# A four-layer graph kernel on one core: first tiles multiplied whole, weights taken from the maxima, two transfers and one addition moved to other queues and engines

## The chip, the core and the metric

The kernel runs on one core of one Trainium2 chip. The metric is the time of one execution in microseconds (us), the median of several; lower is better. Before the change the median of three runs is 1739.96 us (1731.03 to 1744.2).

## What is computed

The input is `x` (4096 nodes by 128 features) and a dense matrix `adj` (4096 by 4096). Four layers follow, each with a residual: `x = x + layer(relu(layernorm(x)))`. The host hands the kernel `adj` and its transpose.

```python
def layer0(x, adj):                       # hyperbolic layer
    res = proj(tanh(norm(mx) / norm(x) * artanh(norm(x))) * mx / norm(mx))   # mx = x @ weight.T
    xt  = logmap0(proj(mobius_add(res, proj(expmap0(bias)))))
    return proj(expmap0(relu(logmap0(proj(expmap0(adj @ xt))))))
layer1: silu(adj @ (silu(adj @ x @ W + b)) @ W + b)
layer2: adj/rowsum @ x @ W_in + adj.T/rowsum @ x @ W_out
def layer3(x, A):                         # d = 1/sqrt(rowsum)
    z  = leaky_relu(d * (A @ (d * x)) @ W1 + b1)
    d2 = |z_i|^2 + |z_j|^2 - 2 z @ z.T
    S  = exp(-sqrt(d2) / 2), only the 4 largest of each row kept
    A2 = S + A;   d2 = 1/sqrt(rowsum(A2))
    return d2 * (A2 @ (d2 * x)) @ W2 + b2
```

## The kernel before the change

The product of the matrix with the features is done in 14 sweeps (`SWEEPS`, index `s`), two for each product, one for each half of 2048 columns. A sweep runs over 32 tiles `t` of 128 x 2048 numbers (1 MB). In the first twelve sweeps a tile is loaded by SyncE's queue (SP) into one of four buffers (`raw`) or, for five tiles that stay, into `kept`; ScalarE writes its leading part (`hi_part`), VectorE the rest (`lo_part`), and TensorE does three products of 4 matmuls each, 12 in all. Tiles named in `WHOLE[s]` skip `lo_part` and are multiplied in one product of 4 full fp32 matmuls. The loops over t from 16 on are hardware loops; what comes before them is written out.

Every engine runs its own program in order and waits on counters: `v_step`, `a_step`, `p_step` count the named steps of VectorE, ScalarE and TensorE in `STEPS`; `hi_ready`, `lo_ready`, `tile_done`, `zz_done`, `zz_out`, `ranked`, `gp` count the items of their kind.

- **Entry** (`enter()` on VectorE and ScalarE). The layer norm of two halves of `x`, a turn and a product with the first weight on TensorE, sums of squares (`mx_sq`, on ScalarE; `hh` and `hh_sum`, on VectorE), the norm of the bias (`bias_point`, between the two `mx_sq`), then some 70 small operations of VectorE on 128 x 32 numbers (`h_...` to `c_out`, with `artanh` twice), which ask ScalarE for square roots, logarithms and a tanh. Last come 32 scaled copies of the bias (`cb`, ScalarE) and 32 combinations (`out0`, `out1`, VectorE), which are the first operand. In between stand `hi_part` and `lo_part` of the first tiles. Sweep 0 begins when `out0` is there, and its first tile needs the split of the operand, which stands behind `out1` on VectorE.
- **Embed and distances.** After sweep 11 TensorE multiplies the embed weight, VectorE makes `z` in four quarters (`embed_quarter`), TensorE turns them (`turn`), ScalarE and VectorE split the turned columns (`make_zT`), and the squares of z's rows go to a row `sq_row` by a transfer of SP (`spread_squares`, counted by `sq_in`). Then for 32 blocks `k`: TensorE makes 4 pieces of distances (`distances(k, c)`: per bank three products of z and one of ones with `sq_row`), ScalarE moves each piece out (`leave`), VectorE takes the 8 largest and their places (`rank`: MAX8 and FIND_INDEX8). Three buffers hold distances; one of them (k mod 3 = 2) lies in `raw` slots 2 and 3. From block 10 on TensorE also multiplies 16 tiles of sweep 12 (`whole`).
- **Weights and rows.** For each group of 4 blocks ScalarE makes weights from the maxima (`weigh`, `root`), VectorE inverts (`invert`), GpSimd scales the rows (`settle`), and SP stores them to memory (`store_rows`). After all eight groups GpSimd gathers 128 times 128 rows by index; ScalarE scales them (`scale_near`), VectorE sums them (`sum_near`), and TensorE adds the sums in (`near_quarter`) while it multiplies the rest of sweeps 12 and 13.
- **End** (`fold_out`). For each half ScalarE copies the sums to `yT`, TensorE multiplies the last weight in four quarters (`mix_quarter`), VectorE adds the bias to the residual (`biased`) and then the scaled products (`out0` to `out3`), and SP stores.

SP's order in the tail: loads of sweep 12 in slots 0 and 1, row stores as they come, then the two loads into slots 2 and 3 (which wait for all 32 ranks), the last row store, and the other loads.

## Time and profile before

| what | us |
|---|---|
| median of three runs | 1739.96 |
| profiled execution | 1734.91 |
| its span | 1733.1 |
| entry, to the first product of sweep 0 | 77.3 |
| sweeps 0 to 11 | 77.3 to 1226 |
| embed, to the first MAX8 | 1226 to 1250.6 |
| distances and ranks | 1250.6 to 1547 |
| from the last rank to the first gather | 1547 to 1556.9 |
| gathers beside the last tiles, end | 1556.9 to 1733.1 |

TensorE is busy 1624.4 us (94%), VectorE 1368.5 (79%), ScalarE 1125.3 (65%), GpSimd 150.2 (9%). Times count from the start of the span. A row of a timeline reads: start, busy time, engine, line, operation, what it writes and reads, how many were merged, and in brackets how long the engine stood idle just before and what ended that. "Busy" TensorE matmuls overlap each other, so prices of products are taken from distances between starts.

### The profile page before, as it was taken

To read this page: it belongs to the slowest core of one execution; us is meant where nothing else is said; L and a number is where in the kernel's file an instruction comes from. 1 tells how busy PE (TensorE), PEld (TensorE's weight loads), DVE (VectorE), ACT (ScalarE), POOL (GpSimd) and SP (SyncE) were. 2 spreads that over 40 slices of the span, in tenths; PEclk is the share of its full clock that TensorE was granted. 3 is DMA by queue.
4 is the path that set the end of the run, shared out by engine and by line. 5 is a ranking of instruction groups with operands and counts; after the bars stand their busy time and mean duration, and the time that the engine had idled before them with its cause. 6 is when DMAs were issued, how large, how long until landed. Compare 5 with 4: busy or idle time off the path is not lost.

```text
span 1733.1 us, 19442 instructions
## 1 busy us (share of the span) xinstructions
PE 1624.4 (94%) x6714; PEld 1204.0 (69%) x6714; DVE 1368.5 (79%) x1168; ACT 1125.3 (65%) x1301; POOL 150.2 (9%) x200
## 2 busy tenths in 40 slices
PE   2299999999999999999999999999899999989998
PEld 2178677677878777778777787877676777744454
DVE  7788888888888888888888889887699999861132
ACT  6677977776777778877777677766565555532222
POOL 0000000000000000000000000000000100017775
PEclk9599999999999999999999999999899999999999
DMA  5199796898989798999888897979101221249887
GB/s 187 54 352 385 276 371 257 314 340 333 352 300 376 285 382 311 366 329 379 326 326 332 313 370 262 383 275 336 71 1 31 73 73 55 79 141 372 314 305 232
DMA packets 76301, 460.02 MB, mean 265 GB/s; under 512 B 9344, under 2 KB 19008, under 8 KB 22080
## 3 DMA queue, kind: packets, MB, share of 16 engines
q1 hardware_dynamic: 72128, 450.62, 70.5%
q0 software_dynamic: 4096, 8.40, 1.5%
q8 instruction: 45, 0.74, 0.2%
q14 instruction: 32, 0.26, 0.0%
HBM read 454.75 MB, written 4.19 MB: 265 GB/s over the span
## 4 chain that ended last, share of the span: by engine, by line
PE 65%; DVE 13%; ACT 6%; POOL 6%; DMA 5%; issue 4%; SPq 0%; POOLq 0%; ACTq 0%; DVEq 0%
PE ps L1322 49%; POOL operand L1195 6%; DVE lo L881 4%; PE ps L1260 3%; PE ps L1248 3%; PE ps L1250 3%; PE ps L1209 2%; PE ps L1249 2%; DMA raw<-adj_t 2%; PE ps L1251 2%; DVE sm L1102 2%; DVE sm L1100 2%; ACT hi L650 2%; DMA operand<-rows,sm 1%; ACT operand L568 1%
## 5 line engine op out<-in xcount | busy, mean ns | idle before, releaser
L881 DVE TENSOR_TENSOR lo<-raw,hi 128x2048 fp32r<-128x2048 f32 x349 | 798.4, 2290 | 149.6 <-PE ps L1322 108.6
L1322 PE MATMUL ps<-hi,split_x 128*128 128x512 f32 x2928 | 728.9, 391 | 0.0
L1322 PEld LDWEIGHTS ps<-hi,split_x 128*128 128x128 f32 x2928 | 552.0, 189 | 119.9
L650 ACT CAST hi<-raw 128x2048 fp32r<-128x2048 f32 x230 | 437.7, 1913 | 161.5 <-DMA raw<-adj_t 142.5
L1322 PE MATMUL ps<-lo,split_x 128*128 128x512 f32 x1464 | 412.8, 404 | 68.2 <-DVE split_x L1130 45.4
L1322 PEld LDWEIGHTS ps<-lo,split_x 128*128 128x128 f32 x1464 | 259.3, 189 | 163.8 <-issue 56.8
L647 ACT ACTIVATE hi<-raw 128x2048 fp32r<-128x2048 f32 x123 | 235.7, 1917 | 66.8 <-DMA raw<-adj 35.4
L1260 PE MATMUL ps<-raw,operand 128*128 128x512 f32 x472 | 210.2, 600 | 4.6 <-DMA raw<-adj_t 4.6
L1260 PEld LDWEIGHTS ps<-raw,operand 128*128 128x128 f32 x472 | 90.1, 193 | 111.3 <-issue 107.0
L1195 POOL DMA_INDIRECT operand<-rows,sm x128 | 124.2, 971 | 42.1 <-issue 37.2
L1174 POOL TENSOR_TENSOR pairs<-near_w 128x8 f32<-128x8 f32 x8 | 1.6, 202 | 1441.5 <-ACT near_w L723 1441.5
L1086 DVE TENSOR_TENSOR operand<-operand 128x256 f32<-128x256 f32 x32 | 13.6, 426 | 141.8 <-ACT operand L711 136.9
L711 ACT ACTIVATE operand<-operand,near_w 128x128 f32<-128x128 f32 x128 | 40.9, 390 | 128.2 <-DMA operand<-rows,sm 128.2
L1248 PE MATMUL ps<-hi 128*128 128x512 f32 x256 | 108.7, 425 | 6.2 <-DMA lo<-sq_part 3.4
L1250 PE MATMUL ps<-hi 128*128 128x512 f32 x256 | 102.3, 400 | 0.0
L1249 PE MATMUL ps<-hi 128*128 128x512 f32 x256 | 101.2, 395 | 0.0
L1251 PE MATMUL ps<-lo,two_rows 128*128 128x512 f32 x256 | 100.3, 392 | 0.0
L737 ACT ACTIVATE operand<-ps,neg_sq 128x1024 f32<-128x1024 f32 x44 | 48.9, 1116 | 47.0 <-PE ps L1251 44.5
L737 ACT ACTIVATE work<-ps,neg_sq 128x1024 f32<-128x1024 f32 x44 | 48.7, 1114 | 44.5 <-PE ps L1251 44.4
L737 ACT ACTIVATE raw<-ps,neg_sq 128x1024 f32<-128x1024 f32 x40 | 44.6, 1116 | 40.0 <-PE ps L1251 39.9
L1130 DVE TENSOR_TENSOR split_x<-operand,split_x 128x512 fp32r<-128x512 f32 x96 | 65.7, 685 | 0.3
L1248 PEld LDWEIGHTS ps<-hi 128*128 128x128 f32 x256 | 48.6, 190 | 24.0 <-issue 7.3
(212 smaller groups left out, 1270.5 us busy)
## 6 DMA issues: line engine op xcount, KB each, us to landing
raw<-adj_t SPq DMA_DIRECT2D x354, 1024.0 KB, 5.1
raw<-adj SPq DMA_DIRECT2D x64, 1024.0 KB, 5.0
kept<-adj_t SPq DMA_DIRECT2D x5, 1024.0 KB, 7.5
rows<-operand SPq DMA_DIRECT2D x8, 256.0 KB, 5.8
operand<-rows,sm POOLq DMA_INDIRECT x128, 4.9
out<-res SPq DMA_DIRECT2D x8, 256.0 KB, 4.5
weight_ident<-eye SPq DMA_DIRECT2D x1, 64.0 KB, 7.3
weight_ball<-w_ball_t SPq DMA_DIRECT2D x1, 64.0 KB, 4.1
```

What stands on the lines that cost most here:

```text
L647: nc.scalar.activation(hi[:, n % HI, :], tile, ACT.Identity, accum_out=sums[:, half, bass.ds(t + BODY * i, 1)]).then_inc(hi_ready, 1)
L650: nc.scalar.copy(hi[:, n % HI, :], tile).then_inc(hi_ready, 1)
L737: nc.scalar.activation(dist[k % DISTS][:, c * 2 * BANK:(c + 1) * 2 * BANK], pair(n).rearrange("p b n -> p (b n)"), ACT.Identity, bias=neg_ ...
L881: nc.vector.tensor_tensor(lo[:, n % LO, :], loaded(s, t), hi[:, n_hi % HI, :].bitcast(F32), ALU.subtract).then_inc(lo_ready, 1)
L1130: nc.vector.tensor_tensor(split_x[:, n % 2, :, 1, :], operand[src][:, bass.ds(GROUP * g + BODY * i, GROUP), :], split_x[:, n % 2, :, 0, :] ...
L1195: nc.gpsimd.indirect_dma_start(near_rows[:, k % NEAR, t, :], None, rows_dram, bass.IndirectOffsetOnAxis(ap=top_at[:, k, t:t + 1], axis=0)) ...
L1248: nc.tensor.matmul(bank, z_lo, zT[:, 0, cols], start=True, stop=False)
L1249: nc.tensor.matmul(bank, z_hi, zT[:, 1, cols], start=False, stop=False)
L1250: nc.tensor.matmul(bank, z_hi, zT[:, 0, cols], start=False, stop=False)
L1251: ins = nc.tensor.matmul(bank, two_rows[:], sq_row[:, cols], start=False, stop=True)
L1260: ins = nc.tensor.matmul(ps[:, 4 * half + b, :], operand[src][:, t, :], loaded(s, t)[:, b * BANK:(b + 1) * BANK], start=(t == 0), stop=Tru ...
L1322: ins = nc.tensor.matmul(ps[:, 4 * half + b, :], w, tile[:, b * BANK:(b + 1) * BANK], start=(t == 0 and j == 0), stop=True, skip_group_che ...
```

## The change

What it does, part by part:

1. `WHOLE[0]` gets tiles 0 to 3, so that they need no `lo_part` and no split of the operand, only `out0`; the two `lo_part` calls inside `enter()` go, and the loads into their buffers wait for `tile_done` instead of `lo_ready`.
2. In the entry `bias_point` moves to the very start, behind a transfer of its own (`ball_in`) that is issued first; TensorE starts on `mix_in` (two weights) rather than on all 11 constants; the second `hh` sum moves from VectorE to ScalarE (`hh1`); `artanh` takes two logarithms of ScalarE (`logs`) and a subtraction in place of a division and its neighbours; `cb` counts by quarters, and two `hi_part` move.
3. In embed VectorE finishes all four quarters of z before `make_zT`; TensorE's first two `distances` stand between the turns; for block 0 the product with `sq_row` is split off into `first_squares`, so that only it waits for the transfer.
4. The last two early loads (slots 2 and 3) wait for block 29, the last that lies there, and stand ahead of the store of group 6; the store of group 7 is issued by ScalarE's queue.
5. `weigh` waits for the last MAX8 of its group and no longer for the last FIND_INDEX8.
6. The bias of the end is added by GpSimd after groups 0 and 1 (`add_bias`), and VectorE's two `biased` steps go.

```diff
-WHOLE = [(), (1, 8, 9, 10), ...
+WHOLE = [(0, 1, 2, 3), (1, 8, 9, 10), ...
...
+            sp.dma_start(ball_bias[:], every_row(b_ball)).then_inc(ball_in, 16)
             for h in range(2):
                 sp.dma_start(half_of(res, h), ...).then_inc(x_in[h], 16)
...
                 if s_ < LAST and last_slot[s, t] >= 2:
-                    sp.wait_ge(ranked, 2 * NK)
+                    sp.wait_ge(ranked, 2 * last_in_raw + 2)
...
-            for g in range(n_early // 4, NG - 1):
+            for g in range(n_early // 4, NG - 2):
                 store_rows(g)
             for at_ in loads[n_early + 2:n_early + 4]:
                 load_last(*at_)
-            store_rows(NG - 1)
+            store_rows(NG - 2)
...
+            def logs(u, pre):
+                nc.scalar.activation(w(18), u, ACT.Ln, bias=1.0)
+                did(0, pre + "ln", nc.scalar.activation(w(19), u, ACT.Ln, bias=1.0, scale=-1.0))
...  # enter() of ScalarE
+                bias_point()
                 for h in range(2):
                     wait(act, "v", 0, f"vareps{h}")
...
                     if h == 1:
-                        bias_point()
+                        for _ in square_sums(0, "hh1", by_tile(sink(2)), half_of(rows, 1), half_of(w(9), 1)):
+                            pass
...
-                wait(act, "v", 0, "m_ratio")
-                did(0, "m_ln", nc.scalar.activation(w(19), w(18), ACT.Ln))
+                wait(act, "v", 0, "m_clip")
+                logs(w(14), "m_")
+                hi_part(0, 2)
                 wait(act, "v", 0, "c_out")
...
-                act.wait_ge(ranked, 2 * GROUP * (g + 1))
+                act.wait_ge(ranked, 2 * GROUP * (g + 1) - 1)
...
             weigh(NG - 1)
             root(NG - 1)
+            act.wait_ge(gp, len(GP) * NG)
+            nc.scalar.dma_start(rows_view[:, group_rows(NG - 1), :], ...).then_inc(rows_out[NG - 1], 16)
...  # artanh of VectorE
-                did(e, pre + "plus", nc.vector.tensor_scalar(w(15), u, 1.0, None, ALU.add))
-                did(e, pre + "minus", nc.vector.tensor_scalar(w(16), u, -1.0, 1.0, ALU.mult, ALU.add))
-                did(e, pre + "inv", nc.vector.reciprocal(w(17), w(16)))
-                did(e, pre + "ratio", nc.vector.tensor_tensor(w(18), w(15), w(17), ALU.mult))
...
+                did(e, pre + "logs", nc.vector.tensor_tensor(w(19), w(18), w(19), ALU.subtract))
...  # enter() of VectorE
-                lo_part(0, 0)
                 wait(dve, "a", 0, "m_norm")
...
-                lo_part(0, 1)
                 for h in range(2):
-                    wait(dve, "a", 0, f"cb{h}")
                     for k in range(HK):
+                        if k % QUARTER == 0:
+                            wait(dve, "a", 0, f"cb_{k // QUARTER}{h}")
...  # fold_out of VectorE
-                did(e, "biased", nc.vector.tensor_tensor(half_of(res, e % 2), half_of(res, e % 2),
-                                                         per_feature(bias["last"]), ALU.add))
...  # embed on VectorE
                         embed_quarter(s + 1, q)
-                        if q == 2:
-                            dve.wait_ge(tile_done, NK * s)
-                        if q >= 2:
-                            make_zT(q - 1, quarter_cols(q - 2))
-                    make_zT(3, quarter_cols(2))
-                    make_zT(4, quarter_cols(3))
+                    dve.wait_ge(tile_done, NK * s)
+                    for q in range(4):
+                        make_zT(1 + q, quarter_cols(q))
...  # GpSimd
+            def add_bias(h):
+                wait(pool, "a", KINDS.index("rows") + 1, "out")
+                nc.gpsimd.tensor_tensor(half_of(res, h), half_of(res, h), per_feature(bias["last"]), ALU.add)...
             for g in range(NG):
                 settle(g)
+                if g < 2:
+                    add_bias(g)
...  # TensorE
+            def first_squares(c):
+                pe.wait_ge(sq_in[c // 2], 32)
+                for j in range(2):
+                    ins = nc.tensor.matmul(pair(c)[:, j, :], two_rows[:], sq_row[:, cols], start=False, stop=True)
+                ins.then_inc(zz_done, 1)
...
-            distances(0, 0)
-            distances(0, 1)
             for q in range(4):
                 wait(pe, "v", LAST + 1, f"leaky{q}")
                 turn(1, range(q * QUARTER, (q + 1) * QUARTER))
+                if q == 2:
+                    distances(0, 0)
+                if q == 3:
+                    distances(0, 1)
...
             flat_squares(1)
+            for c in (2, 3):
+                distances(0, c)
+            for c in range(4):
+                first_squares(c)
```

ScalarE's program at its start, before: a table load, then the square root of the layer norm's first half (`std0`, 128x16), and the sixteen operations that write its rows.

```order
L668 ACT_TABLE_LOAD
L668 ACTIVATE sm<-sm 128x16 [waits v_step]
L671 ACTIVATE operand<-res,sm 128x128 [waits v_step]
L671 ACTIVATE operand<-res,sm 128x128 x15
L668 ACTIVATE sm<-sm 128x16 [waits v_step]
```

The same place with the change; L663 to L669 are `bias_point`, L682 is `std0`.

```order
L663 ACT_TABLE_LOAD
L663 ACTIVATE hi,bb<-ball_bias 128x128 [waits ball_in]
L665 ACT_TABLE_LOAD
L665 ACTIVATE bb<-bb 128x1 [waits setup_a]
L667 ACT_TABLE_LOAD
L667 ACTIVATE bb<-bb 128x1 [waits setup_v]
L669 ACTIVATE hi,bb<-ball_bias 128x128 [waits setup_v]
L682 ACT_TABLE_LOAD [waits v_step]
L682 ACTIVATE sm<-sm 128x16 [waits setup_a]
L685 ACTIVATE operand<-res,sm 128x128 [waits v_step]
```

A table load now stands directly ahead of `std0`, and the wait for VectorE's variance (`v_step`) stands on the load.

TensorE's program in embed, before: the turn of the last quarter, the turn of the squares (L1215), and the third piece of block 0, whose first product waits for the transfer of the squares (`sq_in1`).

```order
L1220 MATMUL ps<-weight_ident,operand 128x128 [waits v_step]
L1220 MATMUL ps<-weight_ident,operand 128x128 x3
L1215 MATMUL ps<-weight_ident,sm 128x128 [waits zt_lo,a_step]
L1248 MATMUL ps<-hi 128x512 [waits sq_in1,sq_lo,zt_lo]
L1249 MATMUL ps<-hi 128x512
L1250 MATMUL ps<-hi 128x512
L1251 MATMUL ps<-lo,two_rows 128x512
```

With the change: the end of the fourth piece of block 0, then the four `first_squares` (L1280) and the start of block 1.

```order
L1267 MATMUL ps<-hi 128x512
L1268 MATMUL ps<-hi 128x512
L1269 MATMUL ps<-hi 128x512
L1280 MATMUL ps<-lo,two_rows 128x512 [waits sq_in0]
L1280 MATMUL ps<-lo,two_rows 128x512
L1280 MATMUL ps<-lo,two_rows 128x512 [waits sq_in0]
L1280 MATMUL ps<-lo,two_rows 128x512
L1280 MATMUL ps<-lo,two_rows 128x512 [waits sq_in1]
```

The wait for the transfer has moved from ahead of the third piece's products to behind all of block 0's products of z.

SP's queue at the last rank, before (L478 loads a tile of sweep 12 or 13, L456 stores the rows of a group).

```order
L478 DMA raw<-adj_t 128x2048 [waits tile_done]
L456 DMA rows<-operand 128x4x128 [waits gp] x4
L478 DMA raw<-adj_t 128x2048 [waits ranked,lo_ready] x2
L456 DMA rows<-operand 128x4x128 [waits gp]
L478 DMA raw<-adj_t 128x2048 [waits tile_done] x42
```

SP's queue with the change (L485 loads, L463 stores).

```order
L485 DMA raw<-adj_t 128x2048 [waits tile_done]
L463 DMA rows<-operand 128x4x128 [waits gp] x3
L485 DMA raw<-adj_t 128x2048 [waits ranked,lo_ready] x2
L463 DMA rows<-operand 128x4x128 [waits gp]
L485 DMA raw<-adj_t 128x2048 [waits tile_done] x42
```

ScalarE's program there with the change: `weigh` and `root` of group 7, the store, and the scaling of the first gathered rows.

```order
L736 ACTIVATE near_w<-sm 128x16 [waits ranked]
L738 ACTIVATE near_w<-near_w,eps 128x16 [waits ga]
L740 ACT_TABLE_LOAD
L740 ACTIVATE near_w<-near_w 128x16 [waits ga]
L745 ACT_TABLE_LOAD
L745 ACTIVATE gs<-gs 128x4 [waits gp]
L826 DMA rows<-operand 128x4x128 [waits gp]
L728 ACTIVATE operand<-operand,near_w 128x128 [waits fetched0]
```

The store of group 7 has left SP's queue for ScalarE's, and the 42 later loads no longer stand behind it.

## Rows read from the trace of the kernel before

**Rows 1.** Busy time per stretch: stretch, length, each engine (instructions), granted clock, DMA, GB/s.
```profile
1226.00:1250.60 24.60, 17.44 (x87) 14.42 (x88) 11.83 (x28) 12.95 (x45) 0.00 (x0) 0.79 0.00 1
1326.00:1538.00 212.00, 211.48 (x804) 150.65 (x803) 199.73 (x75) 114.97 (x122) 16.35 (x43) 1.00 0.19 64
1557.00:1630.00 73.00, 73.00 (x171) 32.30 (x170) 9.40 (x26) 16.60 (x52) 55.33 (x59) 1.00 0.97 358
```

**Rows 2.** Timeline of the entry, all engines.
```profile
30.32 0.31 ACT L655 ACTIVATE hi<-ball_bias 128x128 fp32r<-128x128 f32 x1
36.28 0.28 ACT L579 ACTIVATE hi<-ps 128x128 fp32r<-128x128 f32 x1
40.54 1.28 ACT L683 ACT_TABLE_LOAD   x1
55.93 2.29 DVE L881 TENSOR_TENSOR lo<-raw,hi 128x2048 fp32r<-128x2048 f32 x1
62.68 9.45 ACT L698 ACTIVATE work<-ball_bias,sm 128x128 f32<-128x128 f32 x32 [2.84 <-DVE sm L959]
77.32 2.04 PE L1322 MATMUL ps<-lo,split_x 128*128 128x512 f32 x4 [45.45 <-DVE split_x L1130]
```

**Rows 3.** Chain that ended last, sweep 0: start, length, what (merged).
```profile
87.58 83.50 PE ps L1322 x360
```

**Rows 4.** Timeline of embed, all engines.
```profile
1234.84 0.69 DVE L1094 TENSOR_TENSOR hi<-ps,hi 128x512 fp32r<-128x512 f32 x1 [1.63 <-ACT hi L591]
1240.29 0.27 DVE L1007 SCALAR_TENSOR_TENSOR sq_part<-ps,sq_part 16x128 fp32r<-16x128 f32 x1
1240.68 2.12 ACT L737 ACTIVATE operand<-ps,neg_sq 128x1024 f32<-128x1024 f32 x2 [0.61 <-DVE neg_sq L1148]
1243.15 0.77 PE L1248 MATMUL ps<-hi 128*128 128x512 f32 x1 [3.44 <-DMA lo<-sq_part]
1250.58 4.43 DVE L1100 MAX8 sm<-operand 128x8 f32<-128x4096 f32 x1 [9.93 <-ACT operand L737]
```

**Rows 5.** Timeline from the last rank to the first gather, all engines.
```profile
1542.46 4.42 DVE L1102 FIND_INDEX8 sm<-sm,work 128x8 uint32<-128x4096 f32 x1
1546.95 0.82 SPq L478 DMA_DIRECT2D raw<-adj_t  x2
1550.54 0.18 DVE L1107 RECIPROCAL dlast<-gs 128x4 f32<-128x4 f32 x1 [3.67 <-ACT gs L728]
1553.46 0.38 SPq L456 DMA_DIRECT2D rows<-operand  x1
1556.85 1.16 POOL L1195 DMA_INDIRECT operand<-rows,sm  x1 [3.41 <-DMA rows<-operand]
```

**Rows 6.** Timeline of TensorE alone, same place.
```profile
1544.25 5.37 PE L1260 MATMUL ps<-raw,operand 128*128 128x512 f32 x8 [2.23 <-DMA raw<-adj_t]
1552.01 63.70 PE L1260 MATMUL ps<-raw,operand 128*128 128x512 f32 x144 [2.39 <-DMA raw<-adj_t]
```

**Rows 7.** Groups of GpSimd's instructions: line, shapes, count | busy, mean ns | idle before.
```profile
L1195 POOL DMA_INDIRECT operand<-rows,sm x128 | 124.2, 971 | 42.1 <-issue 37.2 <-DMA rows<-operand 3.4 <-DVE kept L1088 0.9
L1183 POOL TENSOR_SCALAR operand<-operand,gs 128x128 f32<-128x128 f32 x32 | 18.8, 605 | 0.8
```

**Rows 8.** VectorE's bias of the first half (timeline), and GpSimd beside it (chain).
```profile
1672.22 2.28 DVE L1071 TENSOR_TENSOR res<-res,bias_last 128x2048 f32<-128x2048 f32 x1
1672.58 2.73 POOL operand L1195
```

**Rows 9.** Timeline of the end, TensorE and VectorE.
```profile
1718.07 3.60 PE L1260 MATMUL ps<-raw,operand 128*128 128x512 f32 x8
1723.22 2.94 PE L1209 MATMUL ps<-weight_last,work 128*128 128x128 f32 x24 [1.56 <-ACT work L748]
1723.40 2.29 DVE L1071 TENSOR_TENSOR res<-res,bias_last 128x2048 f32<-128x2048 f32 x1
1727.74 1.16 PE L1209 MATMUL ps<-weight_last,work 128*128 128x128 f32 x8 [0.68 <-ACT work L748]
```

More of the change, by code:

```diff
@@ L70 @@
 NORM_V = ["stats", "diff", "msum", "vsum", "dsq", "var", "vareps", "rstd", "shift"]
-ARTANH_V = ["plus", "minus", "inv", "ratio", "sq", "p1", "p2", "p3", "p4", "small", "gap", "pick", "artanh"]
+ARTANH_V = ["sq", "p1", "p2", "p3", "p4", "small", "logs", "gap", "pick", "artanh"]
 STEPS = {
@@ L84 @@
         "a": ["std0", "h_00", "h_10", "h_20", "h_30", "std1", "h_01", "h_11", "h_21", "h_31",
-              "mx_sq0", "mx_sq1", "norms", "h_ln", "tanh", "m_norm", "m_ln", "cb0", "cb1"],
+              "mx_sq0", "hh1", "mx_sq1", "norms", "h_ln", "tanh", "m_norm", "m_ln"]
+        + [f"cb_{q}{h}" for h in range(2) for q in range(4)],
         "p": [f"{n}_{q}{h}" for h in range(2) for n in ("hT", "mx") for q in range(4)]},
@@ L98 @@
     "embed": {"v": ["z0", "leaky0", "z1", "leaky1", "z2", "leaky2", "z3", "leaky3"], "a": YT + ["z_sq"], "p": NAT},
-    "fold": {"v": ["biased", "out0", "out1", "out2", "out3"], "a": YT, "p": NEARS + NAT},
-    "last": {"v": ["biased", "out0", "out1", "out2", "out3"], "a": YT,
+    "fold": {"v": ["out0", "out1", "out2", "out3"], "a": YT, "p": NEARS + NAT},
+    "last": {"v": ["out0", "out1", "out2", "out3"], "a": YT,
              "p": NEARS[:3] + NAT[:3] + [NEARS[3], NAT[3]]},
@@ L331, in graph_layers @@
         neg_done = sem("neg_done")
+        biased = sem("biased")
         zz_done = sem("zz_done")
@@ L507, in _ @@
                         load(t, i)
+            last_in_raw = max(k for k in range(NK) if k % DISTS == 2)
             loads = list(last_no)
@@ L681, in enter @@
                         pass
-                wait(act, "v", 0, "hh_sum1")
+                wait(act, "v", 0, "hh_sum0")
                 did(0, "norms", nc.scalar.activation(sm[:, 11:13, :], sm[:, 9:11, :], ACT.Sqrt))
-                wait(act, "v", 0, "h_ratio")
-                did(0, "h_ln", nc.scalar.activation(w(19), w(18), ACT.Ln))
+                wait(act, "v", 0, "h_clip")
+                logs(w(14), "h_")
                 wait(act, "v", 0, "arg2")
@@ L908, in enter @@
                         did(0, f"hT_{q}{h}", nc.vector.tensor_copy(work[:, h, cols], acc(h)[:, cols]))
-                    did(0, f"hh{h}", nc.vector.tensor_tensor(by_tile(pad[h]), half_of(rows, h), half_of(rows, h), ALU.mult))
-                    did(0, f"hh_sum{h}", row_sum(half_of(w(9), h), by_tile(pad[h])))
-                bias_point()
+                    if h == 0:
+                        did(0, "hh0", nc.vector.tensor_tensor(by_tile(pad[0]), half_of(rows, 0), half_of(rows, 0), ALU.mult))
+                        did(0, "hh_sum0", row_sum(half_of(w(9), 0), by_tile(pad[0])))
                 for h in range(2):
@@ L1136, in _ @@
                         split_group(t // GROUP)
-                    if (s, t) in lo_no and lo_no[s, t] >= AHEAD_LO:
+                    if (s, t) in lo_no:
                         lo_part(s, t)
@@ L1154, in _ @@
             invert(NG - 1)
+            dve.wait_ge(biased, 2)
             for k in range(NK):
@@ L1185, in settle @@
                 ins.then_inc(gp, 1)
+            def add_bias(h):
+                wait(pool, "a", KINDS.index("rows") + 1, "out")
+                nc.gpsimd.tensor_tensor(half_of(res, h), half_of(res, h), per_feature(bias["last"]), ALU.add).then_inc(biased, 1)
             for g in range(NG):
                 settle(g)
+                if g < 2:
+                    add_bias(g)
             for q in rows_out:
```

52 lines of the change are left out of this document (31 added, 21 removed).

## Prediction, made before the changed kernel ran

> **What bounds the kernel now.** I read the windows by stage first. In the sweeps and beside the last tiles TensorE is never idle: 73.00 of 73 us, with the DMA engines at 0.97 [rows 1]. In distances and ranks it is busy 211.48 of 212 us and VectorE 199.73, so VectorE has 12.3 us to spare there. In embed TensorE is busy 17.44 of 24.6 us at a clock of 0.79 [rows 1]. Nothing can be won from TensorE's own work; there is time only where it does not work: the entry (77.32 us before its first product [rows 2]; then 83.50 us for 30 tiles of sweep 0, 2.78 each [rows 3]), embed, and the hand-over from ranks to gathers. From the first gather on two chains run side by side, GpSimd's 128 gathers and TensorE's tiles. Last I read the timelines of those three places and of the end, to see what each waits for.
>
> **Entry: 9.3 us won (6 to 11).** Two costs come first. The bias load ahead of x costs SP one more issue, about 0.4 us (in the tail, below, two take 0.82). The table load ahead of `std0` now waits for VectorE, and one takes 1.28 us [rows 2]. So ScalarE's rows come some 1.7 us later. Between the squares, the bias chain (30.32 to 36.28, 5.96 us) goes and 16 squares for `hh1` come; priced like the 32 scaled copies (9.45/32 = 0.295 each [rows 2]) they take 4.7 us, with the last one's drain some 4.9. ScalarE's second `mx_sq` then ends 0.7 us later; VectorE, without its `hh` sum, is ready sooner, and I charge 0.4.
>
> Behind that it shortens. Each `artanh` loses four small operations and gets one; three at about 0.27 us (the nearest row, [rows 4]) are 0.8, twice. The `lo_part` of 2.29 us [rows 2] in the second block goes. The second logarithm's table load (1.28) loses the cover of the missing 0.82: 0.5 back. The copies then start at 62.68 + 0.4 − 0.8 − 0.8 − 2.3 + 0.5 = 59.7 (62.68 is in [rows 2]). `out0` needs half of them (4.7 us) and VectorE's last quarter behind: at most a quarter of the 5.2 us from the last copy (62.68 + 9.45 = 72.13) to the first product [rows 2], and I take 1.1. TensorE starts at 65.4 or 65.5 in place of 77.32: 11.9 us.
>
> Of this the whole tiles give some back. A split tile takes 2.78 us; a whole one has 8 records, and 171 of them took 73.00 us, so 3.42 each [rows 1]. Four times 0.64 is 2.6. That leaves 9.3. If the load for `std0` is hidden after all it is 10.6; if the bias load or ScalarE's squares hold up more, 6 to 8. VectorE's lost `lo_part` calls hide nothing else.
>
> **Embed: 4.5 us won (2 to 5.5).** Before, the fourth quarter of z stood behind a wait of 1.63 us and a `make_zT` of 0.69 [rows 4]; without them the last `sq_part` (1240.29) begins at 1238.0. From its end to the product that waits for the transfer took 2.6 us [rows 4], so the squares are there at 1240.9. Meanwhile TensorE does the 12 products of z for pieces 3 and 4 (12 x 0.23 = 2.8 us by [rows 3]). Then come two products with `sq_row` per piece (0.46), and four `leave` at 1.06 each [rows 4]: with the first at 1241.8, MAX8 begins at 1246.0 in place of 1250.58. Everything after goes at that pace, since VectorE and TensorE are both nearly full.
>
> **Tail: 2.4 us won (−3.5 to 5.3), with 0.2 at the end.** `weigh(7)` now runs beside the last FIND_INDEX8 (to 1546.88), so `invert`, queued on VectorE behind it, starts at 1546.9 in place of 1550.54: 3.6 us [rows 5]. The store goes out at 1549.9 in place of 1553.46. Before, it had the DMA engines nearly to itself (only the two loads of 1546.95 ahead of it, 6.5 us earlier), and the first gather came 3.4 us after its issue [rows 5]. Now SP's queue already moves tiles: a tile of 1 MB at 358 GB/s is 2.9 us [rows 1]. With nothing ahead the first gather starts at 1553.3 (3.5 earlier), behind one tile at 1556.2 (0.6), behind three at 1562.1 (5.3 later). TensorE takes a whole tile in 3.42 us and the engines carry one in 2.9, so mostly one is under way, and I take one. Why not all four buffers: the two loads for block 29 go out some 6 us sooner than 1546.95 and are through by then.
>
> TensorE's side allows as much. It waited 2.39 us for a raw tile at 1552.01 [rows 6], and the tile after the earlier wait took 5.37 in place of 3.42 [rows 6]; with earlier loads both the wait and one such slow restart go, 4.3 us.
>
> Then the gathers. They are issued back to back, 124.2 us of work [rows 7]. One took 2.73 us beside VectorE's `biased` where the mean is 0.97 [rows 7, 8], and that step goes: 1.8 us for the first half; the second `biased` stands after the last gather. Together 0.6 + 1.8 = 2.4.
>
> The rows of [rows 8] also go against a rule of the Trainium skill: "SBUF — State Buffer", section "Who interferes with whom", reports that a `tensor_tensor` was not seen to stall the writing of DMA descriptors. By it the 1.8 would be 0 and the sum 14.6; the measured row decides, unless the one long gather had another cause.
>
> At the end VectorE's second `biased` (1723.40, 2.29 us) goes too, but TensorE's last products came at 1727.74 behind ScalarE's copy, not behind VectorE [rows 9]; of 2.29 I take 0.2.
>
> **GpSimd's two bias additions: nothing.** No row shows such an operation. Below, it can't be less than the sixteen 128x128 scalings it equals in size, 16 x 0.605 = 9.7 us [rows 7]; above I take twice that for its second operand, 19. GpSimd is busy 16.35 of 212 us here [rows 1], so the next `settle` is hardly late. The cost would be VectorE's, if it is held up: a rival below.
>
> **Sum.** 9.3 + 4.5 + 2.4 + 0.2 = 16.4 us. The profiled execution took 1734.91 us and would take 1718.5. It lies 5.05 below the median of 1739.96; on the median the forecast is 1723.6, 0.94% faster. About 1% is what a measurement of this kernel can tell from no change, so the forecast lies on that line.
>
> **Rivals.**
> - *The store is held behind three tiles.* The tail loses 5.3 − 1.8 = 3.5 in place of winning 2.4: a gain of 10.5, 1729.5 us. For it: the engines' share of 0.97 [rows 1], and four buffers that can all be waiting. Against: the store has a queue of its own. The Trainium skill, "DMA: Bandwidth & Descriptors", section "Queues, rings and completion order", says that each DMA engine takes turns among queues packet by packet; by that rule 1 MB loads would only halve the store's rate, and the next case would be the truer one.
> - *The store lands as if alone.* Then gathers gain 5.3, and TensorE (4.3) sets the end: 18.3, 1721.7 us.
> - *The clock falls in embed.* TensorE's stretch there is at 0.79 [rows 1]; if the 20 products of block 0's second half run at the lower level (1.2 in place of 2.4 GHz), they take 4.6 us more, of which some 2 lie under the transfer. Embed gains 2: 13.9, 1726.1 us.
> - *The entry does not speed up the sweep.* The loads of tiles 4 to 7 into the first four buffers now wait for TensorE (`tile_done`), no longer for `lo_part`. If TensorE then waits for each, some 2.5 us go: 1726.1 us. For it: a load of 2.9 us against 3.42 of a tile leaves 0.5 each; against: sixteen engines keep that pace in [rows 1].
> - *Slower: GpSimd's additions hold VectorE up.* If MAX8 and FIND_INDEX8 stand still while an addition of t us runs, VectorE loses 2t less its spare 12.3 us [rows 1]. With t = 9.7 that is 7.1, and 9.3 are left: 1730.7 us. With t = 19 it is 25.7: 9.3 us slower than before, 1749.3. It decides from t = 14.4 on (2t − 12.3 = 16.4). For it: the two engines did hold each other up in [rows 8]. Against: MAX8 reads one operand where `biased` reads two. The Trainium skill, "SBUF — State Buffer", section "Who interferes with whom", says that a VectorE operation with at most one input in that memory does not contend with GpSimd, outside two-port modes; by it this rival falls away.
>
> **Chances.** Forecast 0.40, store held 0.22, store alone 0.13, clock 0.10, loads 0.07, additions 0.08 (half at each t). The likeliest case has its own range of 1720 to 1727. Of the forecast half lies beyond 1% (1722.6 or less), 0.20; with the store alone, 0.13, and 0.05 from the clock and load cases where the entry gives its 10.6 or more, faster has 0.38. Slower is half the last case with a little for both dear costs at once, 0.05; the rest, 0.57, is the same. The range from 1714 (entry and embed at their upper bounds, 11 and 5.5, with the tail at 5.3, give 1718; 4 more for the spread of the runs) to 1733 (a gain of 7: the embed and the tail at their lower bounds with the entry at 8.5) leaves out less than 2 in 10.
>
> **What would show it.** Entry: first product of sweep 0 near 65.4, a table load directly before `std0`, four tiles of 3.4 us. Embed: the wait at the first product with `sq_row` near 1 us, and the first MAX8 13.8 us earlier than now, at about 1236.8. Tail: `invert` right behind the last FIND_INDEX8, the store's landing (5.4 us after issue; 2.5 or 11 would be the rivals), no gather of 2.7 us, no pause of TensorE before the tile of 1552. The additions: their length, and whether MAX8 beside one is longer than 4.43 [rows 4]. Most would be wrong if the first product comes later than 70, or if the distances stage is longer than its 296 us (1250.6 to the end of the last rank [rows 4, 5]), since then the gain of the front is lost in the middle.

## The result, and the profile after

The changed kernel takes 1729.02 us (median of 17 runs, 1722.19 to 1732.08), the kernel before 1733.95 in as many runs beside it (1728.3 to 1744.2). The medians lie 4.9 apart; the ratio of executions beside each other is 0.996, with a 95% interval of 0.9946 to 0.9974: 4.5 to 9.4 us faster, some 6.9, within 1%. The forecast was 1723.6, 16.4 us faster. The time lies inside the range of 1714 to 1733, on the figure of a rival: the store held behind three tiles, 1729.5.

That the time lies there is partly luck. The forecast was counted from 1739.96, the median of three executions; with 17 the kernel before takes 1733.95. Counted from there the forecast is 1717.6, the rival 1723.5 and the upper end of the range 1727, below the measured time. As a gain, 6.9 us lie at the small end of the range (7) and under the rival's 10.5.

The profiled executions are 1732.07 and 1734.91 us, and their spans 1730.2 and 1733.1. The difference of 2.9 between the spans is what is left of two larger parts. The first MAX8 comes 11.65 us earlier (1238.93; 1250.58 in [rows 4]); from there to the end of the span it takes 491.3 us in place of 482.5, so 8.8 are given back.

The way to the first MAX8 in the changed kernel, from the timelines of ScalarE, TensorE and VectorE (columns as in [rows 2]).

```profile
59.85 4.78 ACT L714 ACTIVATE work<-ball_bias,sm 128x128 f32<-128x128 f32 x16 [0.29 <-DVE sm L976]
66.17 16.62 PE L1352 MATMUL ps<-raw,operand 128*128 128x512 f32 x32 [32.13 <-DVE operand L982]
1217.68 3.84 PE L1229 MATMUL ps<-weight_embed,work 128*128 128x128 f32 x32 [0.75 <-ACT work L776]
1230.81 0.28 DVE L1024 SCALAR_TENSOR_TENSOR sq_part<-ps,sq_part 16x128 fp32r<-16x128 f32 x1 [0.55 <-ACT sq_part L594]
1234.05 2.02 PE L1280 MATMUL ps<-lo,two_rows 128*128 128x512 f32 x8
1238.93 4.43 DVE L1115 MAX8 sm<-operand 128x8 f32<-128x4096 f32 x1 [7.75 <-ACT operand L754]
```

The first product stands at 66.17 (forecast 65.4; 77.32 in [rows 2]). The products with the embed weight begin at 1217.68, 8.4 us before the 1226.11 of the trace of before, and MAX8 11.65 before: the entry has kept 8.4 of its 11.15, and embed adds 3.2.

The tail, from the timeline of all engines (answering to [rows 5]):

```profile
1527.01 0.33 SPq L485 DMA_DIRECT2D raw<-adj_t  x1
1527.38 2.15 SPq L463 DMA_DIRECT2D rows<-operand  x3
1529.63 1.16 SPq L485 DMA_DIRECT2D raw<-adj_t  x2
1535.19 0.16 DVE L1122 RECIPROCAL dlast<-gs 128x4 f32<-128x4 f32 x1
1536.60 36.49 SPq L485 DMA_DIRECT2D raw<-adj_t  x12
1538.10 0.39 ACTq L826 DMA_DIRECT2D rows<-operand  x1
1552.65 1.16 POOL L1215 DMA_INDIRECT operand<-rows,sm  x1 [14.58 <-DMA rows<-operand]
```

The store of group 7 in the page's part on DMA issues (the last number is the median time from issue to landing, here of one):

```profile
rows<-operand ACTq DMA_DIRECT2D x1, 256.0 KB, 13.7
```

Everything up to the store came as worked out: `invert` stands right behind the last FIND_INDEX8, and the store goes out at 1538.10, 15.4 us before that of [rows 5], 11.65 from the front and 3.7 here. Then it takes 13.7 us to land. The first gather starts 4.2 us earlier than before, where 15 had been won.

What follows from that, in TensorE's timeline (answering to [rows 6, 9]):

```profile
1532.89 3.67 PE L1289 MATMUL ps<-raw,operand 128*128 128x512 f32 x8 [2.49 <-DMA raw<-adj_t]
1538.15 62.04 PE L1289 MATMUL ps<-raw,operand 128*128 128x512 f32 x144 [1.59 <-POOL operand L1196]
1660.66 6.15 PE L1229 MATMUL ps<-weight_last,work 128*128 128x128 f32 x32 [5.39 <-ACT work L765]
1710.52 3.60 PE L1289 MATMUL ps<-raw,operand 128*128 128x512 f32 x8
1717.78 5.49 PE L1229 MATMUL ps<-weight_last,work 128*128 128x128 f32 x24 [3.66 <-ACT work L765]
```

And in ScalarE's, the last scaling of gathered rows (L728) ahead of the copies (L765) that TensorE waits for, at the end of each half; the last line is the last one's counterpart in the kernel before:

```profile
1658.86 1.28 ACT L728 ACTIVATE operand<-operand,near_w 128x128 f32<-128x128 f32 x4 [3.95 <-DMA operand<-rows,sm]
1660.05 2.02 ACT L765 COPY work<-ps 128x512 f32<-128x512 f32 x4
1715.98 1.28 ACT L728 ACTIVATE operand<-operand,near_w 128x128 f32<-128x128 f32 x4 [3.66 <-DMA operand<-rows,sm]
1717.16 1.53 ACT L765 COPY work<-ps 128x512 f32<-128x512 f32 x3
1722.61 1.53 ACT L748 COPY work<-ps 128x512 f32<-128x512 f32 x3
```

The windows of the two places (columns as in [rows 1]):

```profile
1660.00:1680.00 20.00, 19.34 (x70) 12.41 (x71) 8.04 (x26) 7.17 (x21) 15.17 (x16) 0.86 0.55 178
1714.00:1730.00 16.00, 7.86 (x41) 7.36 (x40) 5.23 (x18) 3.30 (x8) 0.40 (x1) 0.79 0.24 71
```

TensorE's last whole tile starts 7.5 us before the one of [rows 9], but at the end of each half TensorE must wait 5.39 and 3.66 us for ScalarE's copies, which stand behind the scaling of the last gathered rows. The gathers carry the end now. The last copies of ScalarE, behind the last scaling, come 5.45 us earlier (1717.16 for 1722.61). And after each wait the next products run at the lower clock (0.50 from 1658.7 to 1665.5 and from 1716.8 to 1723.5): 24 of them take 5.49 us where [rows 9] has 2.94. 5.45 less 2.55 is the 2.9 us of the two spans.

GpSimd's addition, from the timelines of GpSimd and VectorE:

```profile
1303.83 4.62 POOL L1203 TENSOR_TENSOR res<-res,bias_last 128x2048 f32<-128x2048 f32 x1
1301.02 4.40 DVE L1115 MAX8 sm<-work 128x8 f32<-128x4096 f32 x1
1305.53 4.42 DVE L1117 FIND_INDEX8 sm<-sm,work 128x8 uint32<-128x4096 f32 x1
```

It takes 4.62 us, and MAX8 and FIND_INDEX8 beside it are as long as ever. The first and the last MAX8 both come 11.6 us earlier, so the additions cost VectorE nothing.

### The profile page after: what moved, and what is told of

Its sections match the earlier page's. It is cut to its first block, busy times and chain, and to the rows that moved or that the text cites. A ratio compares the mean times of both kernels' runs of the same rounds, so it can differ in the third digit from the quotient of the medians.

```text
span 1730.2 us, 19433 instructions
## 1 busy us (share of the span) xinstructions
PE 1631.0 (94%) x6698; PEld 1208.7 (70%) x6698; DVE 1348.9 (78%) x1153; ACT 1131.2 (65%) x1335; POOL 158.3 (9%) x202
## 4 chain that ended last, share of the span: by engine, by line
PE 65%; DVE 13%; POOL 7%; ACT 6%; issue 5%; DMA 4%; POOLq 0%; ACTq 0%; DVEq 0%; SPq 0%
PE ps L1352 49%; POOL operand L1215 6%; DVE lo L898 5%; PE ps L1289 3%; PE ps L1267 3%; PE ps L1269 3%; PE ps L1268 3%; PE ps L1229 2%; PE ps L1271 2%; DMA raw<-adj_t 2%; DVE sm L1117 2%; DVE sm L1115 2%; ACT hi L658 1%; DVE res L993 1%; ACT operand L576 1%
## 5 line engine op out<-in xcount | busy, mean ns | idle before, releaser
L898 DVE TENSOR_TENSOR lo<-raw,hi 128x2048 fp32r<-128x2048 f32 x345 | 789.4, 2291 | 149.9 <-PE ps L1352 105.7
L1352 PE MATMUL ps<-hi,split_x 128*128 128x512 f32 x2896 | 721.0, 391 | 0.0
L1352 PEld LDWEIGHTS ps<-hi,split_x 128*128 128x128 f32 x2896 | 545.7, 188 | 118.7
L1352 PE MATMUL ps<-lo,split_x 128*128 128x512 f32 x1448 | 406.0, 402 | 23.0 <-DVE lo L898 20.1
L1289 PE MATMUL ps<-raw,operand 128*128 128x512 f32 x472 | 206.8, 592 | 4.1 <-DMA raw<-adj_t 2.5
L1101 DVE TENSOR_TENSOR operand<-operand 128x256 f32<-128x256 f32 x32 | 13.7, 428 | 154.0 <-ACT operand L728 154.0
L728 ACT ACTIVATE operand<-operand,near_w 128x128 f32<-128x128 f32 x128 | 40.9, 389 | 140.1 <-DMA operand<-rows,sm 140.0
L1215 POOL DMA_INDIRECT operand<-rows,sm x128 | 123.0, 961 | 53.3 <-issue 37.8
L1271 PE MATMUL ps<-lo,two_rows 128*128 128x512 f32 x248 | 96.7, 390 | 0.0
L1352 PE MATMUL ps<-raw,operand 128*128 128x512 f32 x112 | 52.6, 619 | 32.1 <-DVE operand L982 32.1
## 6 DMA issues: line engine op xcount, KB each, us to landing
rows<-operand ACTq DMA_DIRECT2D x1, 256.0 KB, 13.7
```

Source lines behind the costliest of these rows:

```text
L898: nc.vector.tensor_tensor(lo[:, n % LO, :], loaded(s, t), hi[:, n_hi % HI, :].bitcast(F32), ALU.subtract).then_inc(lo_ready, 1)
L1215: nc.gpsimd.indirect_dma_start(near_rows[:, k % NEAR, t, :], None, rows_dram, bass.IndirectOffsetOnAxis(ap=top_at[:, k, t:t + 1], axis=0)) ...
L1271: ins = nc.tensor.matmul(bank, two_rows[:], sq_row[:, cols], start=False, stop=True)
L1289: ins = nc.tensor.matmul(ps[:, 4 * half + b, :], operand[src][:, t, :], loaded(s, t)[:, b * BANK:(b + 1) * BANK], start=(t == 0), stop=Tru ...
L1352: ins = nc.tensor.matmul(ps[:, 4 * half + b, :], w, tile[:, b * BANK:(b + 1) * BANK], start=(t == 0 and j == 0), stop=True, skip_group_che ...
```

## Experiments

All ratios are to the kernel before, run beside each on the same chip. Since the sweeps alone differ by several us between executions, the trace is read by stretches: from the first product to the embed weight's products, from there to the first MAX8, and from the first MAX8 to the end of the span (482.5 us before, 491.3 after).

**e1, the last store back on SP's queue.**

```diff
             store_rows(NG - 2)
+            store_rows(NG - 1)
             for at_ in loads[n_early + 4:]:
...
-            act.wait_ge(gp, len(GP) * NG)
-            nc.scalar.dma_start(rows_view[:, group_rows(NG - 1), :], ...).then_inc(rows_out[NG - 1], 16)
```

> The changed kernel with one edit: the store of group 7 goes back to SP's queue, behind the store of group 6 and ahead of the 42 later loads. Theory (the store on ScalarE's queue took 13.7 us to land because its 512-byte packets take turns, one by one, with 8 KB packets of SP's tile loads): it lands 2.5 to 4 us after its issue, the first gather starts about 303 us after the first MAX8 instead of 313.7, TensorE no longer waits 5.4 and 3.7 us before the products with the last weight, and the time is 0.3 to 0.5% under that of the changed kernel (about 1721 to 1724 us). Rival 1 (the store is slow for its own sake, or behind the three stores before it): it lands some 13 us after its issue here too, and the time is that of the changed kernel. Rival 2 (gathers are not what ends last): it lands early and the time stays within 0.1% of the changed kernel.

1720.61 us, ratio 0.9914 (0.9896 to 0.9933). The timelines of GpSimd, TensorE and VectorE:

```profile
1239.17 4.43 DVE L1113 MAX8 sm<-operand 128x8 f32<-128x4096 f32 x1 [7.79 <-ACT operand L755]
1533.27 3.67 PE L1287 MATMUL ps<-raw,operand 128*128 128x512 f32 x8 [2.61 <-DMA raw<-adj_t]
1539.02 63.73 PE L1287 MATMUL ps<-raw,operand 128*128 128x512 f32 x144 [2.08 <-DMA raw<-adj_t]
1543.74 1.16 POOL L1213 DMA_INDIRECT operand<-rows,sm  x1 [5.43 <-DMA rows<-operand]
1657.66 3.73 PE L1227 MATMUL ps<-weight_last,work 128*128 128x128 f32 x32
1709.54 2.94 PE L1227 MATMUL ps<-weight_last,work 128*128 128x128 f32 x24 [0.83 <-ACT work L766]
```

The first gather comes 5.4 us behind GpSimd's scaling (a landing of 2.5 to 4 was expected) and 304.6 us behind the first MAX8 (313.7 in the changed kernel), both waits for the sums are gone, and the products are back at 3.73 and 2.94 us. MAX8 to the end takes 480.0 us. Both rivals fall. With the store here the tail brings the size that was forecast for it: 482.5 − 480.0 = 2.5 us, where the prediction had 2.4 + 0.2.

**e2, entry and embed alone; e3, the tail alone.** e2 is the changed kernel with parts 4 to 6 undone, e3 the kernel before with parts 4 to 6.

The core of e2's, against the changed kernel; loads and bias go back in the same way, and e3's is the reverse, against the kernel before.

```diff
-            act.wait_ge(gp, len(GP) * NG)
-            nc.scalar.dma_start(rows_view[:, group_rows(NG - 1), :], ...)
...
-                act.wait_ge(ranked, 2 * GROUP * (g + 1) - 1)
+                act.wait_ge(ranked, 2 * GROUP * (g + 1))
```

> The changed kernel with its whole tail undone (parts 4 to 6: late loads, last store, weigh's wait, bias), so that only entry and embed are changed. Theory (entry and embed gain 11.6 us and the new tail gives most of it back): the first MAX8 comes at 1239 as in the changed kernel, the first gather 306 us behind it as before the change, and the end is 11 to 12 us earlier than before the change: ratio to before 0.993 to 0.994, faster than the changed kernel. Rival (an earlier end of the sweeps is worth little, since loads or gathers in the tail run at their own pace): ratio 0.996 to 0.998, no better than the changed kernel.

> The kernel before the change with parts 4 to 6 alone (late loads, last store on ScalarE's queue, weigh's wait, bias on GpSimd). Theory: the first MAX8 stays at 1250.6, the store lands 12 to 14 us after issue, the first gather starts some 314 us after the first MAX8 instead of 306, TensorE waits for the sums, and the time is 7 to 9 us over that of before (ratio 1.004 to 1.005). The forecast on record for these parts: 2.4 to 2.6 us faster (ratio 0.9985).

e2: 1723.58 us, ratio 0.9927 (0.9902 to 0.9952), below the changed kernel's 0.996 (0.9946 to 0.9974), though the edges of the two intervals overlap. From the first MAX8 (1238.69) to the end of its span (1721.3) are 482.6 us, as before. e3: 1740.61, ratio 1.002 (0.9999 to 1.0042): by its interval not clearly slower than before, and less slow than expected. Its store lands 11.1 us after issue, the first gather starts 311.1 behind the first MAX8, and that MAX8 to the end is 486.6 us, 4.0 longer than before. So the stretch has the sign of the theory, and a size smaller than the 7 to 9 us taken from the changed kernel's one profile. In the page of e3:

```profile
rows<-operand ACTq DMA_DIRECT2D x1, 256.0 KB, 11.1
```

e2 also shows the price of VectorE's `biased` on the gathers again: one gather (at 1660.88) takes 2.22 us beside it, and the 128 take 161.4 us from first to last, in e1, without it, 159.8: 1.6 us, forecast 1.8.

**e4, the store in packets of 2 KB, still on ScalarE's queue.**

```diff
-            nc.scalar.dma_start(rows_view[:, group_rows(NG - 1), :], operand[0][:, group_rows(NG - 1), :]
+            last_rows = rows_dram[GROUP * (NG - 1) * P:, :].rearrange("(p k) f -> p (k f)", k=GROUP)
+            nc.scalar.dma_start(last_rows, operand[0][:, group_rows(NG - 1), :].rearrange("p k f -> p (k f)")
```

> The changed kernel, but the store of group 7 writes each partition's four rows next to each other, in packets of 2 KB instead of 512 bytes (128 packets for 512; the rows of that group stand in another order in memory, so other rows than wanted are gathered). Theory (turns go packet by packet): 8 turns on each DMA engine instead of 32, each behind one 8 KB packet, so that 1 MB of loads passes meanwhile instead of 4: the store lands 5 to 6 us after issue instead of 13.7, the first gather starts some 8 us earlier, and the time falls by 5 to 8 us. Rival (the store waits behind whole tiles that were issued before it, or shares by bytes): it lands 13 us after issue as before, no change of time.

**e9, the loads held until the store has landed.**

```diff
+            sp.wait_ge(rows_out[NG - 1], 16)
             for at_ in loads[n_early + 4:]:
                 load_last(*at_)
```

> The changed kernel, the store of group 7 still on ScalarE's queue, but SP waits until it has landed before it issues the 42 later loads. Theory (the store is slow only while 8 KB packets of later tile loads take turns with its own): it lands 3 to 6 us after its issue (the loads issued before 1531 are nearly through), the first gather starts 304 to 306 us after the first MAX8 instead of 313.7, TensorE waits a few us for the tiles that are held, and the stretch from the first MAX8 to the end falls from 491 to 480 to 484 us. Rival (ScalarE's queue carries 512-byte packets slowly by itself): it lands some 13 us after its issue here too, TensorE waits for tiles besides, and the time is longer than that of the changed kernel.

The DMA issues of e4, then of e9:

```profile
rows<-operand ACTq DMA_DIRECT2D x1, 256.0 KB, 6.9
```

```profile
rows<-operand ACTq DMA_DIRECT2D x1, 256.0 KB, 3.9
```

e4 takes 1724.33 us (ratio 0.9935, 0.9917 to 0.9953), e9 1720.61 (0.9916, 0.9886 to 0.9945). Their first gathers start 306.9 and 303.9 us behind the first MAX8, and from there to the end are 482.7 and 479.9 us. With no later loads beside it, ScalarE's queue carries the same 512-byte packets in 3.9 us: neither the queue nor the packets are slow by themselves. With loads beside it and a quarter of the packets it takes 6.9 us (expected 5 to 6), with all of them 13.7. That is near what turns by packet give: 256 KB in 512-byte packets on 16 engines are 32 turns each, a tile of 1 MB in 128 rows of 8 KB is 8, so four tiles pass meanwhile, 4 x 2.9 = 11.6 us, and with the bare 2 to 4 us of the store 14 to 16; with 8 turns one tile passes, 2.9.

The trace of the changed kernel shows the turns. No packet of ScalarE's queue (q10) starts before 1541.5, 3.4 us behind the issue. Then, until 1551.5, these go (the DMA view of 1541.5 to 1551.5; queue, kind: packets, MB, share of 16 engines):

```profile
q1 hardware_dynamic: 542, 3.92, 93.3%
q10 hardware_dynamic: 528, 0.26, 8.7%
```

3.92 MB of SP's queue (q1) are some 478 rows of 8 KB, nearly one for each of the store's 512 rows, and 3.7 tiles where the count gives four. The count is no more than near. e3's store has the same packets and lands in 11.1 us: its first packet starts 1.6 us behind the issue. There the first later load goes out 0.2 us behind the store, as in e4, and in the changed kernel 1.5 us ahead of it; so 11.1 against 6.9 is the fairer price of the packets. And beside e4's packets (1540.5 to 1545.4) SP's queue moves 1.83 MB, not one tile.

**e5, the stores of groups 3 to 5 earlier** (against e1).

```diff
             for n, at_ in enumerate(loads[2:n_early + 2]):
+                if n == n_early - 1:
+                    for g in range(n_early // 4, NG - 2):
+                        store_rows(g)
                 load_last(*at_)
...
-            for g in range(n_early // 4, NG - 2):
-                store_rows(g)
```

> The kernel of e1 (last store on SP's queue) with the stores of groups 3 to 5 moved ahead of SP's last early load. They are ready since 1489, but stood behind that load, which waits until 1527, and so lay ahead of the loads that TensorE needs next. Theory (those three stores, not the tiles' own transfer, make TensorE wait 2.6 and 2.1 us for the tiles at 1533 and 1539): both waits go, TensorE's last tile ends 4 to 6 us earlier, then the gathers end last; 2 to 3 us under e1. Rival (the late loads for block 29 are late by themselves): the waits and the time stay.

1718.08 us, ratio 0.9901 (0.9881 to 0.9921). The two waits of TensorE fall from 2.61 and 2.08 to 1.64 and 1.67 us (the second now at a later tile), not to nothing; its last whole tile starts 462.8 us behind the first MAX8 in place of 465.9. So the stores were a part of the wait; what makes the rest was not tried. The interval of the time overlaps e1's.

**e6, no whole tiles in sweep 0** (against e1).

```diff
-WHOLE = [(0, 1, 2, 3), (1, 8, 9, 10), ...
+WHOLE = [(), (1, 8, 9, 10), ...
...
                 did(0, "m_guard", ...)
+                lo_part(0, 0)
...
                 did(0, "c_out", ...)
+                lo_part(0, 1)
...
```

> The kernel of e1 without part 1: no whole tiles in sweep 0, the two lo_part calls of VectorE back at their places in the entry. By the prediction on record the whole tiles cost 2.6 us in the sweeps and let TensorE begin on out0 alone: without them the first product comes 6 to 8 us later (73 to 74.5) and the stretch from it to the embed weight's products is 2.6 to 3 us shorter (151.3 to 148.4 in the thousand of 1151), so the first MAX8 is 4 to 5 us later and the time 4 to 5 us longer. Rival (the whole tiles only move the wait): first MAX8 and time within 1 us of e1.

1725.62 us, ratio 0.9939 (0.9917 to 0.9962). TensorE's first product and the embed weight's:

```profile
75.57 2.04 PE L1352 MATMUL ps<-lo,split_x 128*128 128x512 f32 x4 [41.09 <-DVE split_x L1142]
1223.99 3.84 PE L1229 MATMUL ps<-weight_embed,work 128*128 128x128 f32 x32 [0.75 <-ACT work L777]
```

The stretch between them is 1148.4 us. In the three profiles without whole tiles it is 1148.0 to 1148.8 (before, e3, e6), in the nine with them 1149.0 to 1155.9, median 1151.5: 3.1 us between the medians, forecast 2.6. The start is 8.9 us later than in e1, the first MAX8 6.1, the ratio 0.0025 higher (4 us, the intervals overlapping). So by the profiles the rival falls, and part 1 holds most of what the entry brings.

**e7, TensorE's order in embed** (against e1).

```diff
                 turn(1, range(q * QUARTER, (q + 1) * QUARTER))
-                if q == 2:
-                    distances(0, 0)
-                if q == 3:
-                    distances(0, 1)
+                if q < 2:
+                    distances(0, q)
...
             flat_squares(1)
+            for c in range(2):
+                first_squares(c)
             for c in (2, 3):
                 distances(0, c)
-            for c in range(4):
+            for c in (2, 3):
                 first_squares(c)
```

> The kernel of e1 with TensorE's order in embed changed: the first two distances stand behind the first two turns (in the pauses of 1.0 and 1.2 us) and not between the last two, and the squares of the first two pieces come before the products of the last two. Theory (the embed term was missed because the two distances between the last turns, at the lower clock, hold up the turn of the squares): sq_part is done about 2 us earlier, and the stretch from the embed weight's products to the first MAX8 shrinks from 21.3 to 18.5 to 19.5 us. Rival (ScalarE's squares and make_zT set it): the stretch stays at 21 or more.

1716.37 us, ratio 0.9898 (0.9875 to 0.9922). From the embed weight's products to the first MAX8 are 17.5 us (e1 21.3, before 24.5), and `sq_part` starts 11.4 us behind those products in place of 13.1. The windows of embed in e1, e5 and e7 (same columns):

```profile
1218.00:1240.00 22.00, 18.94 (x97) 15.44 (x98) 12.41 (x28) 13.66 (x45) 0.00 (x0) 0.92 0.00 1
```

```profile
1218.00:1240.00 22.00, 18.19 (x101) 14.77 (x101) 13.75 (x28) 14.86 (x47) 0.00 (x0) 1.00 0.00 1
```

```profile
1218.00:1240.00 22.00, 20.01 (x99) 16.00 (x98) 16.01 (x25) 15.97 (x45) 0.00 (x0) 1.00 0.01 2
```

e1 and e5 have the same program in embed. At a clock of 0.92 it takes 21.3 us, at 1.00 19.7 (1218.85 to 1238.57), and e8 (also 1.00) 19.8. e7's embed, which begins at 1215.2, is at 1.00 throughout. So the clock accounts for 1.6 us, and the order, by e7 against e5, for 2.2, in one profile each; the intervals of the times of e1 and e7 overlap.

**e8, the square root's table earlier** (against e1).

```diff
                 act.wait_ge(setup_a, 4)
+                nc.scalar.activation(bb[:, 7:8], bb[:, 6:7], ACT.Sqrt)
```

> The kernel of e1 with one small square root of ScalarE behind bias_point, so that the square root's table is loaded before VectorE's variance is there. Theory (the table load of 1.28 us directly ahead of std0 lies on the entry's path): rows, first product and first MAX8 all come 1.2 to 1.3 us earlier. Rival (TensorE or VectorE's sums set the entry's end anyway): std0 is earlier, the first product not.

1718.26 us, ratio 0.9896 (0.9875 to 0.9917). The two products in its timeline:

```profile
64.81 15.82 PE L1351 MATMUL ps<-raw,operand 128*128 128x512 f32 x32 [32.09 <-DVE operand L981]
1220.75 3.84 PE L1228 MATMUL ps<-weight_embed,work 128*128 128x128 f32 x32 [0.75 <-ACT work L778]
```

The first product is 1.9 us earlier than in e1 and 1.4 earlier than in the changed kernel, where 1.2 to 1.3 were expected; but the sweeps took 1155.9 us in this execution (1149.0 in e7, 1152.9 in e5), so the first MAX8 is later, not earlier. What the sweeps keep of 1.3 us can't be read from one execution, and the intervals of the times overlap: inconclusive beyond the entry.

**e10, e5, e7 and e8 together.** Its edits are the three diffs above.

> The kernel of e1 with the edits of e5 (stores of groups 3 to 5 ahead of SP's last early load), e7 (TensorE's order in embed) and e8 (square root's table loaded early) together. Theory (each edit shortens a stretch of its own: tail 2 to 3 us by e5, embed 2 to 4 by e7, entry 1.3 by e8): 4 to 7 us under e1, ratio to before 0.987 to 0.989. Rival (what the entry and embed gain is lost again in the sweeps, whose length differed by 7 us from execution to execution): not under e5 or e7 by more than 1 us, ratio 0.990.

1710.75 us, ratio 0.9858 (0.9833 to 0.9883): 1.4% faster than before and clear of e1's interval; the rival's 0.990 lies outside, and it is the fastest kernel here. It lies some 9.7 us under e1 by the ratios, more than the 4 to 7 that were expected, though its interval reaches into the expected 0.987 to 0.989. Its first product is at 64.61, the first MAX8 at 1235.04 (2.1 and 4.1 us earlier than in e1), the first gather at 1537.65; its span is 7.5 us shorter than e1's. Embed takes 18.8 us (from 1216.27) and not e7's 17.5, at a clock of 0.93 (1210 to 1236).

## Why the prediction was off, step by step

**The store's landing (the step that failed).** The prediction has "so mostly one is under way, and I take one": the wait was counted in tiles ahead of the store, one, for a landing of 5.4 us. It was 13.7. For 10 us of these SP's tiles do not stand ahead of the store, they take turns with it, nearly one 8 KB row of a load for each of its 512-byte rows (e4, e9 and the trace). Why its first packet waits 3.4 us, and 1.6 in e3, was not tried; the load issued 1.5 us ahead may be a part. `invert` and the store's issue before it came within 0.2 us of where they were put. The rival with three tiles ahead, given 0.22, had nearly the right size (a landing of 11) for a reason that e9 does not bear out: nothing was queued ahead of it in its own queue.

The Trainium skill, "DMA: Bandwidth & Descriptors", section "Queues, rings and completion order", was cited for turns packet by packet, and the runs agree with it (13.7, 6.9 and 3.9 us). The conclusion that I drew from it, half the rate, leaves out that the two queues' packets, as the profile counts them, differ 16 times in size.

**What the delay cost.** That TensorE would stand idle at the end of both halves and come back at a lower clock was in no case of the prediction. It had the two chains as alternatives for the end, not one waiting for the other twice. The clock's part is 2.4 us at 1660 (6.15 for 3.73) and 2.55 at 1717.

**Entry.** Copies at 59.85 (forecast 59.7), first product 66.17 (65.4): 11.15 for 11.9, most of the difference being `out0`'s last quarter and what lies behind it, 1.5 for 1.1 us after the last copy. ScalarE's rows start 2.2 us later (14.94 for 12.77) where 1.7 was counted, so what lies between them and the copies made up some of it. Whole tiles 3.1 by the medians for 2.6: the four of the changed kernel took 16.06 us (66.17 to the next product at 82.23) where 4 x 3.42 are 13.7, a price read at a clock of 1.00; here it is at the lower level, 0.50, up to 71.5 and at 1.00 from there on. Net 8.4 here for 9.3. The load ahead of `std0` stood where it was said to stand and costs its 1.3 us (e8).

**Embed.** 3.2 for 4.5. The term was right where the clock held: 24.5 − 19.7 = 4.8 in e5. In the changed kernel the clock falls to the lower level (0.50 from 1225.2 to 1228.0), behind TensorE's pauses of 1.0 and 1.2 us: the first piece's six products stand 0.43 us apart, the second's 0.23, and the turn of the squares waits behind them. e5 has the same pauses without the fall; what decides is not shown. This is near the size of the rival on the clock, a gain of 3.2 where it had 2, but not its place: it put the fall in the second half of block 0, whose products run 0.23 apart here.

**Tail otherwise.** Late loads, the early `weigh` and the missing `biased` agree as a sum, 2.5 us in e1 for 2.6, but not in their path, so the agreement is partly luck. In e1 the first gather is 1.7 us earlier behind the first MAX8 (304.6 for 306.3) where 0.6 was counted, and `biased` gives 1.6; yet the gathers do not end last there (GpSimd has 0% of the chain that ended last in e1's page, 7% in the changed kernel's). On TensorE's side "both the wait and one such slow restart go, 4.3 us" failed: it still waits 2.49 and 1.59 us for its tiles (2.61 and 2.08 in e1), only the slow restart went (3.67 for 5.37), and its last whole tile starts 1.6 us earlier in e1 (465.9 us behind the first MAX8 for 467.5). The shares of the late loads and of `weigh` were not measured.

**The additions on GpSimd.** Free, as forecast, but the bound was wrong: "it can't be less than the sixteen 128x128 scalings it equals in size", 9.7 us, and it took 4.62. Sixteen small operations are no lower bound for one large one; the Trainium skill, "GPSIMD Engine Reference", section "3.1 Elementwise — side-by-side cycle accounting", lists 4.497 us for this size, and the trace agrees with it. The rival on VectorE falls; the Trainium skill's rule in "SBUF — State Buffer", section "Who interferes with whom", that one input does not contend, agrees with MAX8's 4.40 us beside the addition. The same section's finding that a `tensor_tensor` was not seen to stall descriptor writing does not make the gathers safe here: one took 2.73 us [rows 8] and one 2.22 in e2, beside `biased`, and none more than 1.2 without it. Whether the writing of descriptors waited or the reading of the indices (`sm`), no run tells.

**The count.** 9.3 + 4.5 + 2.6 = 16.4 was forecast. With the store back in SP's queue, e1 has 0.9914, which is 14.9 us of 1734 (11.6 to 18.0 by its interval); the changed kernel 6.9. So about 8 of the 9.5 us that are missing hang on that one transfer. The remaining 1.5 are less than the interval; in the profile the front misses 2.2 (11.65 for 13.8), by the clock in embed and the whole tiles above all.

## What to carry to other kernels

A transfer that something waits for is not made faster by a queue of its own: while another queue streamed, each small packet of this one let nearly one large packet of the other pass. Put it in the streaming queue just ahead of what can wait, or make its packets large. And when one of two chains that meet is sped up, look at every place where they meet, and count the lower clock after each wait.

## What the runs showed of the hardware that was not expected

- 256 KB in 512-byte packets, against a stream of 8 KB packets: 13.7 us to land (11.1 in e3); in 2 KB packets 6.9; without the stream 3.9.
- After a pause of 3.7 us TensorE's next 24 products of 128 columns took 5.49 us, after one of 5.4 us the next 32 took 6.15, at a granted clock of 0.50; in e1, without such pauses, they took 2.94 and 3.73.
- One addition of GpSimd on 128x2048 with two operands takes 4.62 us, half of what sixteen scalings of 128x128 take together (16 x 0.605).
- The same sweeps took 1149.0 to 1155.9 us in executions whose first product differed by no more than 2.1 us; a gain of one us ahead of them can't be seen behind them in one profile.
